# A decoder layer in one launch: weights of the gated network split during the convolution, weights and first input of attention loaded and split during the gated network's last step

**Profiler page.** The page is one execution under the profiler, slowest core; times in us unless marked ns, Lnnn a source line. Parts: engine busy times, 40 slices in busy tenths (PEclk is TensorE's granted clock), DMA queues, the critical chain, the costliest instruction groups (busy, mean ns, idle before and its releaser), DMA issues. The chain is left out here.

```text
span 2521.9 us, 43736 instructions
## 1 busy us (share of the span) xinstructions
PE 2105.6 (83%) x13056; PEld 1442.8 (57%) x13056; DVE 1642.3 (65%) x2920; ACT 1076.4 (43%) x2089; POOL 853.3 (34%) x1260
## 2 busy tenths in 40 slices
PE   6775938988898882589999899999989899984998
PEld 4554826777777772355555555555555555533554
DVE  7997435555555544477777776777767777733776
ACT  4453213232222320245555455545545455552554
POOL 3223614344434431223333333333333333331222
PEclk9998968999999995899999999999999999986999
DMA  3432021111111101444433334433334324201222
GB/s 101 137 125 82 0 82 50 66 67 42 67 58 67 42 26 57 103 79 87 90 98 74 94 63 97 90 86 87 82 68 96 97 70 101 44 18 62 84 83 67
DMA packets 104235, 188.32 MB, mean 75 GB/s; under 512 B 27512, under 2 KB 77560, under 8 KB 97896
## 3 DMA queue, kind: packets, MB, share of 16 engines
q1 hardware_dynamic: 104040, 185.94, 27.5%
HBM read 110.07 MB, written 58.79 MB: 67 GB/s over the span
## 5 line engine op out<-in xcount | busy, mean ns | idle before, releaser
L1525 DVE TENSOR_REDUCE at_mneg<-at_ps_s 128x1 f32<-128x384 f32 (+3 forms) x704 | 436.5, 635 | 92.4 <-PE at_ps_s L1186 90.2
L1307 ACT ACTIVATE at_pt<-at_ps_w 128x512 f32<-128x512 f32 x640 | 373.8, 597 | 271.3 <-PE at_ps_w L1197 265.5
L1388 POOL TENSOR_SCALAR_AFFINE_SELECT at_pt<-at_pt 128x256 f32<-128x256 f32 (+1 forms) x640 | 232.1, 367 | 588.6 <-ACT at_pt L1307 584.9
L1185 PE MATMUL at_ps_s<-at_ks,at_qs 96*128 96x128 bf16 (+3 forms) x1024 | 263.1, 309 | 22.4 <-DMA at_ks<-parts_d 13.7
L1197 PE MATMUL at_ps_w<-at_qs,at_ks 97*128 97x512 bf16 (+3 forms) x1024 | 246.0, 303 | 19.2 <-issue 16.2
L1185 PEld LDWEIGHTS at_ps_s<-at_ks,at_qs 96*128 96x128 bf16 x1024 | 85.1, 100 | 214.2 <-issue 98.8
L705 POOL TENSOR_TENSOR ml_m_lo<-ml_m,ml_m_hi 112x512 fp32r<-112x512 f32 x96 | 124.2, 1301 | 235.3 <-ACT ml_m_hi L643 235.1
L1212 PE MATMUL at_ps_o<-at_pt,at_val 128*32 128x512 f32 (+3 forms) x2048 | 179.4, 445 | 4.2 <-POOL at_pt L1388 4.1
L1186 PE MATMUL at_ps_s<-at_mask,at_ident 128*128 128x128 bf16 (+2 forms) x704 | 174.6, 248 | 0.0
L1344 POOL TENSOR_TENSOR at_parts<-at_rest,at_parts 128x512 bf16<-128x512 f32 x64 | 74.9, 1171 | 244.4 <-ACT at_parts L1293 244.4
L654 ACT ACTIVATE ml_gl<-ml_ps_g 112x512 f32<-112x512 f32 x96 | 55.3, 591 | 213.4 <-PE ml_ps_u L119 213.3
(11 more groups left out here) (235 smaller groups left out, 5718.2 us busy)
## 6 DMA issues: line engine op xcount, KB each, us to landing
parts_d<-at_parts SPq DMA_DIRECT2D x64, 384.0 KB, 2.5
at_ks<-parts_d SPq DMA_DIRECT2D x192, 128.0 KB, 7.7
at_qs<-parts_d SPq DMA_DIRECT2D x32, 384.0 KB, 5.5
pj_xin<-in_x SPq DMA_DIRECT2D x16, 512.0 KB, 4.2
gate_d<-pj_zc SPq DMA_DIRECT2D x16, 512.0 KB, 2.6
xv_all<-pj_turned_xv SPq DMA_DIRECT2D x16, 512.0 KB, 3.2
ml_turned_y<-xv_all SPq DMA_DIRECT2D x16, 512.0 KB, 3.5
ml_x<-gate_d SPq DMA_DIRECT2D x16, 512.0 KB, 4.3
```

The costliest lines, as they stand in the source:

```text
L1185: pe.matmul(out[:, i, :], qs[par][0:ROWS, h, toks], ks[par][0:ROWS, h, 0:(qt + 1) * P], start=i == 0, stop=False)
L1307: act.activation(pt[u % RING][:], ps_w[u % 2][:], ACT.Exp, scale=SCALE).then_inc(exped, 1)
L1388: pool.affine_select(out=diag, in_=diag, compare_op=ALU.is_ge, fill=0.0, base=0, pattern=pattern, channel_multiplier=-1).then_inc(cut, 1)
L1525: dve.tensor_reduce(mneg[:, g, h0 % HG:h0 % HG + count, qt], view_score(ps_s[s % 2], qt, count), AX_X, ALU.max, negate=True).then_inc(maxe ...
```

**Old kernel.**

| what | value |
|---|---|
| time, median of three runs | 2531.43 us |
| profiled execution, its own time | 2524.04 us |
| span of the profile | 2521.9 us |
| TensorE matmul busy | 2105.6 us (83%) |
| VectorE busy | 1642.3 us (65%) |
| ScalarE busy | 1076.4 us (43%) |
| GpSimd busy | 853.3 us (34%) |
| TensorE busy from 950 to 1000 us | 4.51 us, granted clock 0.56 |
| TensorE busy from 328 to 370 us | 5.46 us, granted clock 0.55 |

**Computes.**

```python
# 1: a gated long convolution, then a gated network
z = rmsnorm(u, pre_norm_w) @ in_proj_w.T            # 256 -> 3 * 256
x2, x1, v = split(short_conv(z, short_w, 3 taps) + short_b)
xv = x1 * v
y = (causal_conv(xv, h) + xv * D_skip) * x2         # h: 16 poles per channel
y = y @ out_proj_w.T + u
zm = rmsnorm(y, post_norm_w)
x = layernorm(x + y + (gelu(zm @ l1_w.T) * (zm @ l2_w.T)) @ l3_w.T)     # hidden 672
# 2: causal self-attention plus cross-attention on 64 context rows, 16 heads of 16
y = softmax(causal(q k^T / 4)) v + softmax(qc kc^T / 4) vc
x = layernorm(x + y @ Wp + bp)
# 3: a feed-forward of low rank
x = layernorm(x + (gelu(x @ U1 @ V1 + b1) @ U2) @ V2 + b2)
```

**Change tried.** In the convolution four raw weights of the gated network get buffers of their own and are loaded at the block's start. ScalarE makes their high parts after the evictions of pairs 28 (two weights), 29 and 30, VectorE their low parts one pair later. The gated network drops its split and begins with its first sequence. It also issues, in its step 14, the loads of attention's five weights, parameters and first input, into the space of `xv_all`, which is no longer read then; ScalarE and VectorE split them between the products of step 15. It no longer waits for its last store. Attention drops its loads and its split, sets the row of ones in `ks` by two DMAs from a small tile instead of two memsets on one partition, and waits for its constants one step later.

```diff
+class GatedWeights:      # wo, wg, wu, wd (high and low), ident, wsc, semaphores; at the right end of SBUF
+class Early:             # attention's weights, parameters, xin, ctx2 and five raw weights, placed over xv_all
 def longconv(...)
+        WEIGHTS = {NP - 4: (0, 1), NP - 3: (2,), NP - 2: (3,)}
         sync:
+            for k, w in enumerate((w_out, w_gate, w_up, w_down)):
+                sp.dma_start(raws[k][:], w).then_inc(gw.w_loaded[k], 16)
         scalar:
+            def weight_high(k):
+                act.wait_ge(gw.w_loaded[k], 16)
+                hi = weights[k][0]
+                if k in (1, 2):
+                    act.wait_ge(gw.par_loaded, 32)
+                    for j in range(KT):
+                        act.activation(hi[:, j, :], raws[k][:, j, :], ACT.Copy, scale=gw.wsc[:, j:j + 1]).then_inc(gw.w_high, 1)
+                else:
+                    act.activation(hi[:], raws[k][:], ACT.Copy).then_inc(gw.w_high, 1)
             def step(p, i):
                 act.wait_ge(summed, 2 * p + 2)
                 ...
+                if isinstance(p, int):
+                    for k in WEIGHTS.get(p, ()):
+                        weight_high(k)
         vector:
+            def weight_low(k):
+                hi, lo = weights[k]
+                dve.wait_ge(gw.w_high, (1, 3, 5, 6)[k])
+                if k in (1, 2):
+                    for j in range(KT):
+                        dve.scalar_tensor_tensor(lo[:, j, :], raws[k][:, j, :], gw.wsc[:, j:j + 1], hi[:, j, :].bitcast(F32),
+                                                 ALU.mult, ALU.subtract).then_inc(gw.w_low, 1)
+                else:
+                    dve.tensor_tensor(lo[:], raws[k][:], hi[:].bitcast(F32), ALU.subtract).then_inc(gw.w_low, 1)
             def step(p, i):
                 ...
                 dve.memset(state[par][:, 0:W]...).then_inc(restarted, 1)
+                if isinstance(p, int):
+                    for k in WEIGHTS.get(p - 1, ()):
+                        weight_low(k)
 def mlp(...)
         sync:
-            for k, (w, size) in enumerate(raws):
-                wait(sp, w_low, k)
-                rows = FM if k == 3 else P
-                sp.dma_start(raw[0:rows, 0:size], w.rearrange("p k m -> p (k m)")).then_inc(w_loaded, 16)
+            def load_early():
+                sp.wait_ge(y_fetched, 16 * B)
+                for k in range(5):
+                    sp.dma_start(early.raw[k][:], w_qkcv[k] if k < 4 else w_proj).then_inc(early.w_loaded, 16)
+                sp.wait_ge(x1_stored, 16)
+                sp.dma_start(early.xin[:], x1_d[0:1]...).then_inc(early.x_loaded, 16)
+                ...
             def step(b, par):
                 ...
                     store(b - 1)
+                if isinstance(b, int) and b == B - 2:
+                    load_early()
             store(B - 1)
-            sp.wait_ge(x1_stored, 16 * B)
         scalar:
+            def early_high(k):
+                act.wait_ge(early.w_loaded, 80)
+                act.activation(early.w_hi[k][:], early.raw[k][:], ACT.Copy).then_inc(early.w_high, 1)
                     if k >= 1:
                         product_high(b, par, k - 1)
+                        if is_last(b):
+                            early_high(k - 1)
         vector:
-            for k, (parts, rows, size) in enumerate(...):     # the four splits of the gated network
-                ...
+            def early_low(k):
+                dve.wait_ge(early.w_high, k + 1)
+                dve.tensor_tensor(early.w_lo[k][:], early.raw[k][:], early.w_hi[k][:].bitcast(F32), ALU.subtract).then_inc(early.w_low, 1)
+                    if k >= 2 and is_last(b):
+                        early_low(k - 2)
             over(dve, B, step)
+            early_low(FT - 2)
             add_mlp(B - 1, 1)
             layernorm(B - 1)
 def attend(...)
         sync:
-            ...                                               # loads of the parameters
-            for k in range(5):
-                wait(sp, w_low, k)
-                sp.dma_start(rest[0][:], src...).then_inc(w_loaded, 16)
-            load_ctx(0)
+            sp.wait_ge(ones_made, 1)
+            for i in range(2):
+                sp.dma_start(ks[i][ROWS:ROWS + 1]..., ones[:]).then_inc(keys_set, 16)
             def step(b, par):
+                if isinstance(b, int) and b == -1:
+                    sp.wait_ge(early.x1_stored, 16 * B)
-                if lead:
+                if lead and not (isinstance(b, int) and b == -2):
                     load_x(b + 2)
         tensor:
-            pe.wait_ge(const_set, CONSTS)
-            pe.wait_ge(ones_set, 2)
-            pe.wait_ge(keys_set, 2)
             def step(b, par):
+                if isinstance(b, int) and b == -1:
+                    pe.wait_ge(const_set, CONSTS)
+                    pe.wait_ge(ones_set, 2)
+                    pe.wait_ge(keys_set, 32)
         vector:
-            for i in range(2):
-                dve.memset(ks[i][ROWS:ROWS + 1], 1.0).then_inc(keys_set, 1)
-            for k in range(5):                                # the five splits of attention
-                ...
+            dve.memset(ones[:], 1.0).then_inc(ones_made, 1)
```

More of the change, by code:

```diff
@@ L17 @@
+import math
 from contextlib import ExitStack
@@ L38 @@
 RMS_EPS, LN_EPS = 1e-6, 1e-5
+H, CL = 16, 64
 def wait(eng, sem, value):
@@ L82, in __init__, with sb, place @@
         self.nc, self.ctx, self.tag, self.semaphores = nc, ctx, tag, []
-    def sb(self, name, shape, dt=F32):
-        return self.ctx.enter_context(self.nc.sbuf_tensor(f"{self.tag}_{name}", shape, dt))
+    def sb(self, name, shape, dt=F32, side=None):
+        return self.ctx.enter_context(self.nc.sbuf_tensor(f"{self.tag}_{name}", shape, dt, side=side))
+    def place(self, name, shape, dt, offset):
+        return self.nc.alloc_sbuf_tensor_at(f"{self.tag}_{name}", shape, dt, offset=offset)
     def psum(self, name, shape, dt=F32):
@@ L141, in __init__, with place @@
         self.loads = 16 * (4 + 11)
+class GatedWeights:
+    def __init__(self, nc, ctx):
+        n = Names(nc, ctx, "gw")
+        self.ident = n.sb("ident", [P, P], side="right")
+        self.wsc = n.sb("wsc", [P, KT], side="right")
+        self.wo, self.wg, self.wu, self.wd = (
+            [n.sb(f"{name}{i}", shape, F32R, side="right") for i in range(2)]
+            for name, shape in (("wo", [P, KT, D]), ("wg", [P, KT, FF]), ("wu", [P, KT, FF]), ("wd", [FM, FT, D])))
+        self.par_loaded, self.w_high, self.w_low = (n.sem(s) for s in ("par_loaded", "w_high", "w_low"))
+        self.w_loaded = [n.sem(f"w_loaded{i}") for i in range(4)]
+class Early:
+    def __init__(self, nc, ctx, offset):
+        n = Names(nc, ctx, "ea")
+        self.size = 0
+        def place(name, shape, dt=F32):
+            at = offset + self.size
+            self.size += -(-math.prod(shape[1:]) * (2 if dt == BF16 else 4) // 32) * 32
+            return n.place(name, shape, dt, at)
+        self.ident = place("ident", [P, P])
+        self.heads = place("heads", [P, H // KT])
+        self.w_hi = [place(f"w_hi{i}", [P, KT, D], F32R) for i in range(5)]
+        self.w_lo = [place(f"w_lo{i}", [P, KT, D], F32R) for i in range(5)]
+        self.wc = place("wc", [P, 2, D])
+        self.bias = place("bias", [P, 3, KT])
+        self.bck = place("bck", [P, KT])
+        self.brow = place("brow", [P, 3, D])
+        self.xin = place("xin", [P, QT, D])
+        self.ctx2 = place("ctx2", [P, 2, CL])
+        self.kept = self.size
+        self.raw = [place(f"raw{i}", [P, KT, D]) for i in range(5)]
+        self.par_loaded, self.w_loaded, self.w_high, self.w_low, self.x_loaded, self.ctx_loaded, self.x1_stored = (
+            n.sem(s) for s in ("par_loaded", "w_loaded", "w_high", "w_low", "x_loaded", "ctx_loaded", "x1_stored"))
+        self.pars = 6
 def project(nc, x, w_in, w_scale, taps, tap_bias, c_ident, xv_all, x2_d,
@@ L421, in _, with longconv @@
             over_late(dve, B, step)
-def longconv(nc, f, xv_all):
+def longconv(nc, f, xv_all, gw, w_out, w_gate, w_up, w_down, w_scale, c_ident):
     NP = G // 2
@@ L435, in longconv @@
         state = [n.sb(f"state{i}", [P, W + 1]) for i in range(2)]
+        raws = [n.sb("raw_o", [P, KT, D]), n.sb("raw_g", [P, KT, FF]), n.sb("raw_u", [P, KT, FF]), n.sb("raw_d", [FM, FT, D])]
         ps_u = [n.psum(f"ps_u{i}", [P, 512]) for i in range(2)]
@@ L450, in over_pairs, with _ @@
                 step(p, p % R)
+        WEIGHTS = {NP - 4: (0, 1), NP - 3: (2,), NP - 2: (3,)}
+        weights = (gw.wo, gw.wg, gw.wu, gw.wd)
+        @block.sync
+        def _(sp):
+            for k, w in enumerate((w_out, w_gate, w_up, w_down)):
+                sp.dma_start(raws[k][:], w).then_inc(gw.w_loaded[k], 16)
+            sp.dma_start(gw.ident[:], c_ident).then_inc(gw.par_loaded, 16)
+            sp.dma_start(gw.wsc[:], w_scale).then_inc(gw.par_loaded, 16)
         @block.scalar
         def _(act):
+            def weight_high(k):
```

(92 more changed lines are left out.)

**Effect.** Faster: a run takes 2.3% less time than it did.

The kernel after takes 2472.07 us (median of four runs, 2471.45 to 2475.87), the kernel before 2530.84 us beside it (2527.06 to 2532.19): a ratio of 0.9773 with a 95% interval of 0.9756 to 0.979, or 58.8 us less by the medians. The 7 us between these two differences are the profiled execution of before, which at 2524.04 us was quicker than the runs around it. In thirteen later runs the kernel before took 2523.73 to 2532.76 us (median 2527.4); against that median the change is worth 55.3 us.

A forecast was written before the change was run, and what follows sets the result against it. The prediction took the kernel to be bound, around the change, by two stretches in which TensorE waits for weights, not by work. Terms 24.4 - 3.5 + 35 = 56 us; 2531.4 - 56 = 2475 us, 8 times in 10 between 2463 and 2489.

The forecast's parts named there:

- First place: Start of the gated network: preparation waits only for its own two loads, not four weight loads sharing one buffer; 24.4 us go.
- The convolution: Convolution's scans on VectorE: each low part precedes the next scan and waits for ScalarE's high part; 3.5 us longer.
- Second place: Start of attention: it can open some 2.5 us after the gated network's last layer norm; 35 us go.
- Splits in the last step: Gated network's last step: the splits moved there fit beside TensorE's matmuls; given nothing.
- The other side: Attention: another phase, granted clock 6% lower over roughly 1,000 us eats the 56 us, ending at 2535 us; chance slower 0.02.
- the three forecast terms: Gated network's start, convolution's delay and attention's start: 24.4 - 3.5 + 35 = 56 us less.

**Why the prediction was right, and where a step of it missed.**

The forecast was 2475 us (2463 to 2489) and the kernel takes 2472.07, a ratio of 0.9773 to before (0.9756 to 0.979). The main cause of the gain is what was named: in two places TensorE stood still while weights were loaded through one staging buffer and split, and both stretches lay on the path to the end. From the convolution's end to the end of the gated network's first gated product (the convolution's output times its gate) 31.44 us became 6.85; from the gated network's last layer norm to attention's first transpose 38.06 us became 0.97. Apart, with only the gated network's weights moved the kernel took 2510.21 us (ratio 0.992), with only attention's loads and splits moved 2493.46 (0.9856); the two gains sum to 2.24% against 2.27% for both. TensorE's busy time did not fall (2105.6 and 2109.8 us).

Step by step:

- **First place (the gated network's weights), 24.4 us forecast to go: 24.59 went.** The reading that preparation would wait for its own loads alone is borne out: VectorE's transposes wait 4.12 us for the one load. The larger part is the waiting for loads in turn: of the 31.44 us before, VectorE waited 17.34 for the four weights (3.86 after the convolution's end, then 4.15, 4.03 and 5.30; lines below). With the loads in the convolution but the splits left at the gated network's head, 17.3 of the 20.2 us that the place gains net of the convolution's delay were there, and the kernel took 2476.02 us in one run.
- **The convolution, 3.5 us longer forecast: 4.39.** The mechanism held: a low part stands ahead of the next scan and waits for ScalarE's high part (2.86 us for the first weight). The term was a little too small; its bound of 1.8 us of subtractions per pair did not hold for the pair that carries two weights, whose subtractions take 0.69 and 1.75 us. The delay ate much of what doing the splits there could bring, which is 2.95 us net.
- **Second place (attention's weights), 35 us forecast: 37.09.** The forecast opened attention 2.7 us after the last layer norm; it opens after 0.97. Before, the next stage's first load was issued 3.04 us after that layer norm (961.32 us), since the stage's end waited for its last store; that wait was dropped here too. Of the 37.09 us the two memsets that set attention's row of ones are some 9.5: with them alone replaced, the kernel took 2519.75 us and attention's first transpose came 28.54 us after the layer norm. The rest is the chain of five loads and splits, the loads ahead of it, and that store.
- **Splits in the last step, forecast at nothing: about 2.7 us.** This is the step that missed. The forecast held that the splits of attention's weights fit beside TensorE's matmuls in the gated network's last step. ScalarE and VectorE had the room. It left out GpSimd, whose last low part holds TensorE's last products. A low part there took 1.29 us and takes 1.88, the power for the layer norm 1.01 and then 2.14, and the wait of TensorE ahead of its last products grew from 3.81 to 5.37 us. After that longer pause the products ran 11.57 us at a granted clock of 0.73, before 10.43 us at 0.84. Together that is 1.56 + 1.14 = 2.70 us. All three kernels with these splits show it (waits of 5.37 or 5.38 us, clock 0.73 or 0.74) and none of the three without (3.81 us and 0.84 in each).
- **The other side, attention at a granted clock 6% lower:** it did not come. From attention's first transpose to the end the clock was 0.96 before and after, and the stretch took 1525.56 and 1526.88 us; in all six profiled executions of this case the clock there was 0.95 or 0.96.

VectorE's waits for the four weights in the kernel before, and TensorE's wait ahead of its last products in the gated network, before and after:

```profile
332.46 0.43 DVE L785 CAST ml_wo<-ml_raw 128x512 fp32r<-128x512 f32 x1 [7.03 <-DMA ml_raw<-in_w_out]
...
337.77 1.05 DVE L780 TENSOR_SCALAR ml_raw<-ml_raw,ml_wsc 128x672 f32<-128x672 f32 x2 [4.15 <-DMA ml_raw<-in_w_gate]
...
345.33 1.05 DVE L780 TENSOR_SCALAR ml_raw<-ml_raw,ml_wsc 128x672 f32<-128x672 f32 x2 [4.03 <-DMA ml_raw<-in_w_up]
...
354.17 0.96 DVE L785 CAST ml_wd<-ml_raw 112x1536 fp32r<-112x1536 f32 x1 [5.30 <-DMA ml_raw<-in_w_down]
...
941.97 0.38 PE L117 MATMUL ml_ps_o<-ml_wd,ml_m_hi 112*128 112x256 f32 x1 [3.81 <-POOL ml_m_lo L705]
```

```profile
925.19 0.58 PE L123 MATMUL ml_ps_o<-gw_wd,ml_m_hi 112*128 112x256 f32 x1 [5.37 <-POOL ml_m_lo L796]
```

That the sum came so near is in part luck, as the errors offset each other: the convolution's 0.9 and the last step's 2.7 us were missing, 2.1 and 0.2 us of the two places too. By the traces the three forecast terms and the missing one come to 54.6 us (24.59 - 4.39 + 37.09 - 2.70), and the spans differ by 51.4: the other 3.2 us went the other way in the rest of the span, which holds 2.02 us more ahead of the first place and 1.32 more behind the second. The medians differ by 58.8 us, since the profiled execution of before, 2524.04 us, was 7 us quicker than the median of the runs that the change was measured against.

Why GpSimd slowed is shown in part. In the trace of the changed kernel, every low part of the gated network that is shown alone takes 1.28 to 1.32 us (pairs shown together 2.53 to 2.56, one 2.86), but for three in the last step, at 1.87 or 1.88; these three are the ones beside which VectorE makes a low part of attention's weights, a subtraction of 0.68 or 0.69 us with both inputs in SBUF that starts 0.04 to 0.05 us later. A ScalarE high part beside them does not do it: in earlier steps two low parts beside one took 2.55 or 2.56 us together. The power takes 1.01 to 1.11 us everywhere else and 2.14 beside one such subtraction; it grew by more than the subtraction lasts, which no run explains. It goes the other way too: VectorE's product of two SBUF tensors takes 1.22 us in the two steps where no low part runs beside it, and 1.48 to 1.52 in the fourteen where it starts some 0.4 us before GpSimd's low parts end.

The Trainium skill, SBUF — State Buffer, section "SBUF: two separate sides", says that a VectorE instruction with two SBUF inputs and a GpSimd instruction that reads SBUF exclude each other at a shared port, which whichever starts first holds for its whole instruction. The trace agrees for the product, where VectorE starts second and takes longer, and roughly in size for the low part (0.59 us more beside 0.68). It does not agree on the order in the last step: by the shown starts GpSimd was first there, and it was GpSimd that took longer. That the port is the cause was not tried by itself.

**What to carry to other kernels.**

At a boundary between stages, list what the first product waits for and ask of each load whether its data depends on the stage before; the weights here do not, and loading them early into buffers of their own (attention's in memory that had just come free) was worth far more than where they are split (17.3 against 2.95 us in the first place). Work that is moved into "idle" time is to be checked against the engine that ends the step, not only the one that executes it. Where a term is a wait behind another engine's work, count what that engine does ahead of it too.

**What the runs showed of the hardware.**

A memset on one partition is priced by its elements there: 8192 bf16 elements are shown with 6.88 us, and two in a row start 8.54 us apart (963.11 and 971.65 us; the same distance in the kernel in which only the gated network's weights are moved), while 64 on each of 128 partitions take 0.11 us. The distance is what a memset held VectorE for: with the memsets replaced, VectorE's first instruction of attention came 3.14 us after the gated network's last layer norm; counted so in the kernel before, 958.28 + 3.14 + 2 x 8.54 = 978.50 us, and its first split starts at 978.56. Replacing these 17 us moved attention forward by 9.5 only, since the first split then waits 7.39 us for its load.

The Trainium skill, VectorE: DVE Perf Modes, section "Zero memsets can be issued as uint32 (trn2)", gives a memset one cycle per element whatever the type. At the 0.96 GHz that the page has for the engine this makes 8.53 us (an estimate from that page: 8192 / 0.96). The distance of 8.54 us agrees with it, the shown duration does not.

A boundary between two blocks costs little in itself: 0.97 and 0.96 us from the last layer norm of the gated network to the first transpose of attention, where nothing else has to be waited for. With a wait for the last store, the next block's first load was issued 3.04 us after that layer norm.

A longer pause of TensorE went with slower products behind it. In the last products of the gated network, after a wait of 3.81 us, the first ones took 0.28 to 0.38 us each and the ones after them 0.42; after 5.37 us they took 0.41 almost from the start, and the whole took 1.14 us longer (11.57 against 10.43). Attention's eight first transposes take 1.94 us after 44 us of idling and after 6.89 us alike, at a granted clock of 0.50 (1.2 GHz) both times.
